# Four lanes of a decoder: another order of steps, and query and key parts sent straight to their stacks

### What is the reference?

```
h      = layernorm(x)                                  # per token
q,k,v  = h @ Wq, src @ Wk, src @ Wv                    # src = h (a0, a1, a3) or context (a2, a4)
s      = scale * q_head @ k_head.T  (+ alibi bias, causal mask or context mask)
x      = x + (softmax(s) @ v_head, heads joined) @ Wo  # a1 has no Wo
```

### What was edited?

Four things change.

1. `SPAN` has an entry per step and part (`("split", "a0"): 6.75` and so on, about 110 of them) in place of one per step.
2. When a lane goes from one part to the next, `Plan` sets its clock anew: to the clock at which the lane before it entered that part, plus a quarter of the part's length.
3. `split` sends each slot of parts from SBUF straight to its rows of the stack: twelve transfers for the parts and one for constant rows, plus three for the first sequence of a lane in a part. The `stack` step and the images of parts in DRAM are gone. A row of the stack is now 64 * odd + 8 * dimension + slot, with an eighth slot of zeros (or of what a lane's first sequence put there), so the score matmuls have 64 rows in place of 56.
4. `Plan` lets a chunk of a feed-forward part take a bank that the same step empties, and the signal for o's products follows the order in which they are made.

```diff
-ROWS = 7 * HD
+ROWS = 8 * HD
...
-        return (norm + [("project", s, b), ("split", s, b)] + ([("begin", b)] if s == "a0" else []) + [("stack", s, b)]
+        return (norm + [("project", s, b), ("split", s, b)] + ([("begin", b)] if s == "a0" else [])
...
-SPAN = {"stats": 5.5, "norm": 1.3, "turn_norm": 1.2, "project": 2.2, "split": 7, "begin": 0, "stack": 5,
+SPAN = {"stats": 5.5, "norm": 1.3, "turn_norm": 1.2, "project": 2.2, "split": 9, "begin": 0,
...
+        ("stats", "x1"): 13.94, ("norm", "x1"): 1.36, ("turn_norm", "x1"): 2.15, ("cross_project", "x1"): 4.7,
+        ("cross_khat", "x1"): 2.76, ("cross_scores", "x1"): 3.28, ("cross_turn", "x1"): 9.32,
+        ("cross_out", "x1"): 7.14,
...
-                free = sorted((-1 if e is None else place[e], n) for n, e in enumerate(emptied) if e is None or e in place)
+
+                at = {None: -1, **place, **({v: len(place)} if v[0] == "chunk" else {})}
+                free = sorted((at[e], n) for n, e in enumerate(emptied) if e in at)
...
             clock[lane] += span(v)
+            if todo[lane] and v[0] != "begin" and todo[lane][0][0] != "begin" and todo[lane][0][1] != v[1]:
+
+                s = todo[lane][0][1]
+                if s in entered:
+                    clock[lane] = entered[s] + length(s) / STREAMS
+                entered[s] = clock[lane]
...
+            def slot_of(stack, lane, slot, n):
+
+                return stack[slot::8, lane, :, 0:n]
+
             def split(s, b):
+
                 lane, nk = stream_of(s, b), ATT[s][0]
                 biased = int(s in ("a1", "a2"))
+                for c, ready in ((0, part0), (1, part1), (2, parts_ready)):
+                    after(ready, s, b)
+                    if c == 0:
+                        sp.dma_start(slot_of(qs, lane, 6, SEQ), rows_q[biased]).then_inc(stack_ready[lane].s, 16)
+                        if first_of_lane(s, b):
+                            keys = image_k[biased, 0, 0] if nk == SEQ else image_kc[0, 0, 0]
+                            sp.dma_start(slot_of(ks, lane, 6, nk), keys).then_inc(constant_rows[lane].s, 16)
+                            for tile, n in ((qs, SEQ), (ks, nk)):
+                                sp.dma_start(slot_of(tile, lane, 7, n), rows_q[0, :, 0:n]).then_inc(stack_ready[lane].s, 16)
+                    for tile, n, at, slots in ((qs, SEQ, 0, Q_SLOTS), (ks, nk, SEQ, K_SLOTS)):
+                        first, step, count = slots[c]
+                        for slot in range(first, first + step * count, step):
+                            sp.dma_start(slot_of(tile, lane, slot, n),
+                                         parts[:, lane, c, at:at + n]).then_inc(stack_ready[lane].s, 16)
...
-                for c, ready in ((0, part0), (1, part1), (2, parts_ready)):
-                    after(ready, s, b)
-                    for image, n, at, slots in ((image_q, SEQ, 0, Q_SLOTS), (image_of_keys(s), nk, SEQ, K_SLOTS)):
-                        first, step, count = slots[c]
-                        v = image[biased, lane, first]
-                        dst = bass.AP(v.tensor, v.offset, [[n, P], [step * P * n, count], [1, n]])
-                        src = parts[:, lane, c, at:at + n].unsqueeze(1).to_broadcast([P, count, n])
-                        sp.dma_start(dst, src).then_inc(scratch_in[lane].s, 16)
-
-            def stack(s, b):
-                lane, nk = stream_of(s, b), ATT[s][0]
-                biased = int(s in ("a1", "a2"))
-                after(scratch_in[lane], s, b)
-                if s == "a2":
-                    after(mask_stored[lane], s, b)
-                half = H // 2
-                for odd in range(2):
-                    rows = slice(64 * odd, 64 * odd + HD * SLOTS)
-                    for image, n, dst in ((image_q, SEQ, qs[rows, lane, :, :]), (image_of_keys(s), nk, ks[rows, lane, :, 0:nk])):
-                        v = image[biased, lane, 0, 64 * odd:64 * odd + 64, :]
-                        src = bass.AP(v.tensor, v.offset, [[P * n, SLOTS], [half * n, HD], [1, half * n]])
-                        sp.dma_start(dst, src).then_inc(stack_ready[lane].s, 16)
```

More of the change, by code:

```diff
@@ L1 @@
 from contextlib import ExitStack
+from itertools import accumulate
 import numpy as np
@@ L192 @@
         "o_project": 2.5, "o_scores": 2.9, "o_turn": 0.9, "o_max": 1.6, "o_norm": 1.8, "o_back": 0.9, "o_values": 1.4,
-        "o_out": 3}
+        "o_out": 3,
[32 rows of a table added]
 def span(v):
@@ L244, in __init__, with length @@
         clock = [lag * order.index(lane) for lane in range(STREAMS)]
+        entered = {}
+        def length(s):
+            return sum(span(v) for v in steps_of(s, 0))
         while any(todo):
@@ L267, in __init__ @@
         self.s = sem
-        self.values = {k: by * (i + 1) for i, k in enumerate(keys)}
+        self.values = dict(zip(keys, accumulate(by(*k) if callable(by) else by for k in keys)))
     def at(self, *key):
@@ L469, in on_lane, with first_of_lane @@
             return [(s, b) for s, b in during(step, only=only or None) if stream_of(s, b) == lane]
-        scratch_in = [signal(f"scratch_in{n}", on_lane(n, "split"), 16 * 2 * 3) for n in lanes]
-        stack_ready = [signal(f"stack_ready{n}", on_lane(n, "stack"), 16 * 4) for n in lanes]
+        firsts = [{s: on_lane(n, "split", s)[:1] for s in stages if s in ATT} for n in lanes]
+        def first_of_lane(s, b):
+            return firsts[stream_of(s, b)][s] == [(s, b)]
+        stack_ready = [signal(f"stack_ready{n}", on_lane(n, "split"),
+                              lambda s, b: 16 * (13 + 2 * first_of_lane(s, b))) for n in lanes]
+        constant_rows = [signal(f"constant_rows{n}", [k for k in on_lane(n, "split") if first_of_lane(*k)], 16) for n in lanes]
         mask_stored = [signal(f"mask_stored{n}", on_lane(n, "split", "a2"), 16 * 2) for n in lanes]
@@ L534, in build_decoder @@
         gth_ready = signal("gth_ready", during("o_project"))
-        prod_ready = signal("prod_ready", [(b, 2 * i + n) for _, b, i in during("o_scores") for n in range(2)])
+        made_in = [(key[1], key[2] + 1 if step == "o_scores" else 0) for step, *key in plan.steps if step in ("o_project", "o_scores")]
+        prod_ready = signal("prod_ready", [(b, 2 * i + n) for b, i in made_in if i < NSLOT // 2 for n in range(2)])
         prod_used = signal("prod_used", [(b, i) for _, b, i in during("o_scores")])
@@ L651, in att_max @@
                     pe.wait_ge(stack_ready[lane].s, stack_ready[lane].at(s, b))
+                    if first_of_lane(s, b):
+                        pe.wait_ge(constant_rows[lane].s, constant_rows[lane].at(s, b))
+                    if s == "a2":
+                        pe.wait_ge(mask_stored[lane].s, mask_stored[lane].at(s, b))
                 taken = [take(banks, ("max", s, b, c, odd), max_taken, s, b, c, odd) for odd in range(2)]
@@ L1822, in _ @@
                 sp.dma_start(pbias[:, t, :, :], rows_pb).then_inc(pbias_in, 16)
[L1825 to L1830, removed]
+            for kind in range(2):
+                sp.dma_start(image_k[kind, 0, 0], rows_k[kind]).then_inc(images_set, 16)
+            sp.dma_start(image_kc[0, 0, 0], rows_q[0, :, 0:CTX]).then_inc(images_set, 16)
+            sp.wait_ge(images_set, 16 * 3)
             def triple(rows, n, first):
@@ L1835, in triple @@
                 return bass.AP(v.tensor, v.offset, [[64 * n, 2], [n, 24], [1, min(n, SEQ)]])
[L1837 to L1844, removed]
+            ones_q = triple(rows_q[1], SEQ, 0)
+            for kind in range(2):
+                sp.dma_start(triple(image_k[kind, 0, 0], SEQ, 3), ones_q).then_inc(images_set, 16)
+            sp.dma_start(triple(image_kc[0, 0, 0], CTX, 3), ones_q[:, :, 0:CTX]).then_inc(images_set, 16)
+            def slot_of(stack, lane, slot, n):
+                return stack[slot::8, lane, :, 0:n]
             def split(s, b):
@@ L1849, in split @@
                 if s == "a2":
                     after(mask_ready, s, b)
+                    if first_of_lane(s, b):
+                        after(constant_rows[lane], s, b)
                     for odd in range(2):
-                        sp.dma_start(image_kc[1, lane, SLOTS - 1, 64 * odd:64 * odd + H // 2, :],
+                        sp.dma_start(ks[64 * odd + 6:64 * odd + 7, lane, :, 0:CTX],
                                      maskneg[0:H // 2, lane, :]).then_inc(mask_stored[lane].s, 16)
-                for c, ready in ((0, part0), (1, part1), (2, parts_ready)):
-                    after(ready, s, b)
-                    for image, n, at, slots in ((image_q, SEQ, 0, Q_SLOTS), (image_of_keys(s), nk, SEQ, K_SLOTS)):
-                        first, step, count = slots[c]
-                        v = image[biased, lane, first]
-                        dst = bass.AP(v.tensor, v.offset, [[n, P], [step * P * n, count], [1, n]])
-                        src = parts[:, lane, c, at:at + n].unsqueeze(1).to_broadcast([P, count, n])
```

(9 more changed lines are left out.)

### Where does the old version spend its time?

The page is one execution under the profiler, slowest core; times in us unless marked ns, Lnnn a source line. Parts: engine busy times, 40 slices in busy tenths (PEclk is TensorE's granted clock), DMA queues, the critical chain, the costliest instruction groups (busy, mean ns, idle before and its releaser), DMA issues.

```text
span 4433.4 us, 76880 instructions
## 1 busy us (share of the span) xinstructions
PE 3615.6 (82%) x27060; PEld 2609.0 (59%) x27060; DVE 2864.7 (65%) x8713; ACT 1574.7 (36%) x3434; POOL 803.9 (18%) x2836
## 2 busy tenths in 40 slices
PE   3767778787788779999898998975899998887667
PEld 1333466666444568888666666643688885443336
DVE  4766568888776346666887877755544446776456
ACT  1445444454444234443211111123433333444342
POOL 1101246665111210000010000011100000101112
PEclk9888579999999669999999999987899998888678
DMA  4221000000322000000000000022100002222220
GB/s 137 78 72 57 1 1 11 1 1 24 112 90 66 1 1 9 1 1 1 1 40 1 1 1 1 11 50 71 30 1 1 1 16 69 79 72 64 70 53 18
DMA packets 197083, 145.75 MB, mean 33 GB/s; under 512 B 69200, under 2 KB 180816, under 8 KB 196048
## 3 DMA queue, kind: packets, MB, share of 16 engines
q1 hardware_dynamic: 195696, 126.17, 10.1%
q10 hardware_dynamic: 1008, 14.65, 0.9%
HBM read 83.20 MB, written 57.03 MB: 32 GB/s over the span
## 4 chain that ended last, share of the span: by engine, by line
PE 56%; DVE 22%; ACT 11%; issue 6%; POOL 2%; SPq 2%; DMA 2%; DVEq 0%; ACTq 0%; POOLq 0%
PE banks L909 8%; PE banks L890 8%; PE banks L892 7%; ACT work L1073 4%; PE banks L1006 4%; PE banks L736 3%; ACT work L1036 3%; DVE negm L1381 2%; PE banks L791 2%; PE banks L746 2%; PE banks L994 2%; PE banks L767 2%; PE banks L954 1%; PE banks L961 1%; PE banks L691 1%
## 5 line engine op out<-in xcount | busy, mean ns | idle before, releaser
L909 PEld LDWEIGHTS banks<-weights,work 128*128 128x128 f32 (+1 forms) x4096 | 610.4, 197 | 109.6 <-issue 35.2
L909 PE MATMUL banks<-weights,work 128*128 128x128 f32 (+1 forms) x4096 | 639.6, 284 | 24.1 <-ACT work L1142 19.8
L890 PE MATMUL banks<-xnT,weights 128*128 128x256 f32 x1984 | 634.6, 404 | 27.1 <-ACT work L1142 18.8
L1768 POOL TENSOR_SCALAR rstd<-var 128x2 int32<-128x2 int32 (+1 forms) x192 | 37.1, 193 | 3204.5 <-DVE var L1278 3201.7
L1073 ACT ACTIVATE work<-banks 128x384 f32<-128x384 f32 (+1 forms) x896 | 422.8, 539 | 478.3 <-PE banks L739 166.8
L892 PE MATMUL banks<-xnT,weights 128*128 128x256 f32 x1856 | 567.1, 388 | 0.0
L1036 ACT ACTIVATE work<-banks 128x512 f32<-128x512 f32 (+3 forms) x432 | 221.2, 516 | 664.0 <-PE banks L961 343.9
L892 PEld LDWEIGHTS banks<-xnT,weights 128*128 128x128 f32 x1856 | 363.2, 196 | 52.4
L890 PEld LDWEIGHTS banks<-xnT,weights 128*128 128x128 f32 x1984 | 321.4, 199 | 57.3 <-ACT work L1142 26.0
L1627 DVE SCALAR_TENSOR_TENSOR x<-banks,gates,x 128x128 f32<-128x128 f32 x960 | 289.2, 344 | 53.3 <-PE banks L909 47.8
L1783 POOL TENSOR_SCALAR work<-work 128x256 f32<-128x256 f32 x256 | 281.7, 1100 | 201.8 <-ACT work L1140 192.3
(11 more groups left out here) (257 smaller groups left out, 6748.3 us busy)
## 6 DMA issues: line engine op xcount, KB each, us to landing
q_stack<-image_q SPq DMA_DIRECT2D x160, 224.0 KB
k_stack<-image_k SPq DMA_DIRECT2D x96, 224.0 KB
image_q<-work SPq DMA_DIRECT2D x80, 192.0 KB, 2.1
image_q<-work SPq DMA_DIRECT2D x80, 128.0 KB, 1.9
image_k<-work SPq DMA_DIRECT2D x48, 192.0 KB, 2.3
image_k<-work SPq DMA_DIRECT2D x48, 128.0 KB, 2.0
image_q<-work SPq DMA_DIRECT2D x80, 64.0 KB, 1.7
weights<-in_packed ACTq DMA_DIRECT2D x1, 4226.0 KB, 12.4
```

The lines of the kernel that those rows point to most:

```text
L890: mm = pe.matmul(ps[:, 0:SEQ], w(f"{f}_w1")[:, c * P:(c + 1) * P], xnT[:, lane, :], start=True, stop=True)
L909: mm = pe.matmul(banks_t[:, acc, t * P:(t + 1) * P], hid[p0:p1, lane, chunk % 3, t * P:(t + 1) * P], w(f"{f}_w2")[p0:p1, chunk * P:(chunk ...
```

### What were the times without the change?

| | before |
|---|---|
| time, median of 3 | 4433.08 us (4425.68 to 4435.47) |
| the profiled execution's own time / span | 4435.23 us / 4433.4 us |
| PE matmul busy | 3615.6 us (82%) |
| PE weight load busy | 2609.0 us (59%) |
| DVE busy | 2864.7 us (65%) |
| ACT busy | 1574.7 us (36%) |
| POOL busy | 803.9 us (18%) |
| mean granted TensorE clock | 0.887 of full speed |
| chain that ended last | PE 56%, DVE 22%, ACT 11%, issue 6%, DMA 2%, SyncE's queue 2% |
| DMA moved | 145.75 MB, 197083 packets |

### Did it help?

Change in run time: -5.9%.

The kernel after takes 4168.27 us (median of 4 runs, 4156.66 to 4173.23), beside 4432.66 us before: 264 us less, a ratio of 0.9406 with a 95% interval of 0.9388 to 0.9424.

What follows compares the result with a forecast made beforehand. The prediction saw no single limit: TensorE bound f1, while elsewhere too few lanes had work ready. From 4433 us it took 145 for recovered idle time and 0 net for direct stacks: about 4290 us, range 4150 to 4430.

Steps and rivals of the forecast that it cites:

- Idle time in a0, x0, a2 and a4 is recovered, 30% of 490 us: In a0, x0, x1, a2, a4 and the parts' borders, some 145 us of about 490 idle us is recovered.
- The direct stacks: 0 net, give or take 30 us: Per sequence, issue goes from 6.0 us to 6.6 to 9.5; one hop's saved latency is about spent on it.
- A fresh quarter spacing and spans by part keep lanes out of phase: At each part, one lane's waits should fall on another's matmuls; this was to recover the some 145 us.
- The way to slower: maxima queue behind longer splits: On SyncE's queue, a0 to a4: PE's 50.5 us wait doubles or triples, order gives nothing; about 4530 us, slower 0.15.
- 64 rows cost nothing: In the score matmuls, 64 rows in place of 56 add no time, since a matmul's time goes by its columns.

### Why was the prediction right in direction and too small?

**The outcome.** 4168 us was measured against a forecast of 4290 (range 4150 to 4430): faster, inside the range, with a gain of 264 us for the 143 forecast. The main cause is the new order of steps together with a path to the stacks that is short enough for it; neither gains alone. With the order alone, over DRAM, the kernel took 4492.54 us; with the direct stacks alone 4507.56 us; both slower than the 4432 of before. Of the 262 us between the two profiles, 109 come from the seven parts without stacks, where the order gains by itself: they take 2619 to 2631 us in all four kernels with the new order, whichever path and split span they have, beside 2729 before. The other 150 come from a0 to a4, where only spans, spacing and path together gain (1491 us beside 1641); each kernel with one of them undone needs 1694 to 1786. That the time fell inside the range is in part luck: the forecast gave all of its gain to the order and nothing to the path, and the order with the old path is 60 us slower than before.

**"Idle time in a0, x0, a2 and a4 is recovered, 30% of 490 us."** The direction held, places and size did not. a0, a4 and x1, which the estimate also counted, gave 38, 31 and 26 us, but x0 lost 9 and a2 gave nothing (279.7 both times): 86 us where 145 were forecast (the borders between parts, which it counted as well, are in these numbers). The largest gains were in parts that the estimate had not counted: o, 67 us (781.6 to 714.5), where PE went from 101.11 to 108.22 of 111 us busy in one stretch, and a3, 50 us. Idle time was also only half of the matter: over the whole kernel PE's idle time fell by 119 us, and its busy time by 143 (see the clock below). PE was 91% busy in that stretch of o before; a part with little idle time per us, but 780 us long, has much to give.

**"The direct stacks: 0 net, give or take 30 us."** This step failed. It added issue times, found 6.0 us before and 6.6 to 9.5 after (13 at the measured 0.60 us are 7.8), and took the rest of the path as equal. Two things were missed. The issue sum leaves out the landing of the loads: 7.0 us passed from the start of the last load's issue to the use of its rows with the new order over DRAM, 2.1 us for the last direct transfer. And the term was taken as a number of its own that could be added. It has no such number: the same change of path made the kernel 75 us slower in the old order (4507.56 beside 4432.03), 35 us faster in the new order with a longer split span, and 324 us faster in the order chosen for it. What the path is worth depends first on where the order puts the first score: 18.6 to 21.8 us behind the split's first transfer before, where PE waited only 18.9 us for key stacks over DRAM; 10.5 to 14.7 after, an order in which it waited 56.1 us on the direct path and 288.3 us over DRAM. It does not depend on that alone: with direct stacks and spacing, but one span per step, the score came 12.3 to 15.0 us behind the split, and a0 to a4 took 1694 us, 52 more than before.

**"A fresh quarter spacing and spans by part keep lanes out of phase."** Right as a pair, wrong if either is taken as the cause: with spacing alone the kernel took 4527.51 us, with spans alone 4501.66.

**The way to slower: maxima queue behind longer splits.** The mechanism is real, but not in the kernel after. With direct stacks in the old order PE's wait for the maxima on the line named for it rose from 50.5 to 162.6 us, and the kernel took 4507.56 us, near the 4530 that were forecast for an order that gives nothing. With spacing alone it was 103.2 us, with spans alone 113.4. After, it was 2.0 us on that line and 4.7 on one other. It is the order that removes it: in all four kernels with the whole new order, over either path, PE's waits for these stores are 14 us or less in all.

**"64 rows cost nothing."** This held: the causal score matmuls have a median of 216 ns with 56 rows and with 64.

**The clock.** The part of the gain that was not priced. The granted clock is the mean of a clock with two levels, 1.2 and 2.4 GHz, as a share of the upper one. Of PE's busy time 773.0 us lay at the lower level before and 506.5 after, which is worth about 133 us, half of the whole gain. In a0 the clock rose from 0.82 to 1.00, and 845 matmuls took less of PE's time than 722 had. With the order alone it was 0.79 in the same stretch, and with direct stacks and the split span of 12 it was 0.74. The Trainium skill ("TensorE: Matmul & The Clock Gate", Part 1, What's actually happening) says that the clock falls to half with idleness and returns with activity; the trace agrees: with the order alone, matmuls behind a 3.96 us wait ran at a granted clock of 0.50 and took 0.61 us a pair, where 0.39 is usual at 1.00.

**The bank rule.** It moved nothing: worked out with the old rule, the plan of after has the same steps in the same order and the same banks.

What stays open: which of the other spans of a0 to a4 must fit the split's. A longer split span alone lost the whole gain of these parts (1744 us, 1641 before), and the trace shows new waits in other places, on the norm and on the exponentials; these were not taken apart.

### What carries over to other kernels?

On engines that work in order, a static order of steps and the latencies under it are one design. Shorten a path and keep the order, and nothing need come of it, or the longer hold on a shared queue shows (4507.56 us beside 4432 here); tighten the order without the path, and the engine stands at the first use (4492.54 us). Price such a bundle first at the distance, in the order, between a transfer and its first reader, not as a sum of terms; ask what else moves when that distance changes; and measure any part of it alone before calling it the cause.

### What did the runs show of the hardware that was not expected?

A transfer of 64 KB from SBUF to 16 partitions of SBUF held SyncE's queue for a median of 0.60 us and landed a median of 2.0 us after its issue (1.8 to 11.0). The Trainium skill ("DMA: Bandwidth & Descriptors", Anatomy of one DMA) puts a fixed cost of about 2.0 us on a transfer, fitted on another issue path; the trace agrees. Four loads of 224 KB in a row, from DRAM to the stacks, were usable only 7.0 us after the last issue began in the stretch shown; by the semaphores of the loads, the median over a0, a1 and a3 with the new order over DRAM is 6.8 us.

A share of busy time can fall while an engine does more: 77.56 us for 722 matmuls at a clock of 0.82, 72.14 us for 845 at 1.00.
